# Attention scores of a head pair: two 64-row tiles in place of one stacked 96-row operand

### Which function is being tuned?

```python
scores = jnp.einsum('bhqd,bhkd->bhqk', q, k) / jnp.sqrt(jnp.float32(dk))
scores = jnp.where(mask, scores, jnp.float32(-1000000000.0))
prob = jax.nn.softmax(scores, axis=-1)
out = jnp.einsum('bhqk,bhkd->bhqd', prob, v)
...
return out @ Wo + bo
# stage 2 ends in x + (relu(x @ W1 + b1) @ W2 + b2), stage 3 in a layer norm
```

### What was edited?

Each head of a pair gets its own 64 of the 128 rows (its 16 x 3 part rows and the rows of its maximum lie interleaved, the rest is constant), and its own matmul tile there. k_first, the signs and ScalarE's `set_k_first` are gone. Both row maxima of a pair are taken by the fused add-and-maximum, each bank gets its own bias in `lay_bias`, and a step goes by groups of two slots: bias for both, then the score matmuls of unit b in turns with the turned ones of the other unit. The lag between the two is 15 slots, so that the two lie in different tiles. The count of blocked keys moves from ps_o to ps_d, bias_a gets a second buffer, and most positions in AT move. `weigh_values` goes by quarters, `ffn_out` by halves.

```diff
-LAG = 14
+LAG = 15
...
 AT = {
-    "pe_turn_sums": (3, 3), "dve_normalise": (3, 3), "pe_turn_ctx": 5, "act_take_ctx": 5,
...
+    "pe_weigh": (10, 10, 0, 2), "act_take_sums": (11, 2), "pe_count": 2, "dve_some": 2,
+    "act_max_hi": (8, 0), "dve_max_lo": (9, 1), "pe_turn_max": (10, 4), "act_take_max": (10, 4),
+    "pe_q": 4, "dve_take_q": 4, "act_part_q": 5, "pool_lo_q": 5, "pe_k": 6, "act_take_k": 6, "act_part_k": 7, "pool_lo_k": 8,
+    "pe_v": 14, "act_take_v": 2, "act_x_hi": 15, "pool_x_lo": 15, "pool_bias": 1, "pool_hand_over": 2, "pool_bias_a": 10,
+    "pe_turn_sums": (8, 4, 4), "dve_normalise": (8, 4, 4), "pe_turn_ctx": (10, 6, 6), "act_take_ctx": (10, 6, 6),
+    "pe_project_out": (12, 8, 8), "dve_residual": (12, 8), "dve_norm": 8, "pool_rstd": 9, "dve_norm_out": (12, 14, 15),
+    "pe_hidden": (10, 10, 12, 12), "act_relu": (10, 10, 12, 12), "dve_ffn_residual": (15, 15),
 }
...
+def tile_of(slot):
+
+    return slot % 2
...
+def of_tile(slot):
+    return slice(TILE * tile_of(slot), TILE * (tile_of(slot) + 1))
...
+                sp.dma_start(q_stack[j][a.p][MAX_ROW::MAX_STEP].bitcast(F32), zero_rows[:]).then_inc(stack_ready[j][a.p], 16)
...
                     for c in places:
-                        sp.dma_start(stack[j][a.p][2 * HEAD * c:2 * HEAD * (c + 1)].bitcast(F32),
+                        sp.dma_start(stack[j][a.p][c::ROW_STEP].bitcast(F32),
                                      parts[:, part, j, :].bitcast(F32)).then_inc(stack_ready[j][a.p], 16)
...
+            def scores(b, slot, q):
+                j, rows = block_of(slot), of_tile(slot)
+                last = mm(ps_s[slot % 2][:, q * TOKENS:(q + 1) * TOKENS],
+                          q_stack[j][b.p][rows, pair_of(slot), q * P:(q + 1) * P],
+                          k_stack[j][b.p][rows, pair_of(slot), :], start=(q == 0), stop=(q == HALVES - 1),
+                          skip_group_check=True, tile_position=(TILE * tile_of(slot), 0))
+                if q == HALVES - 1:
+                    last.then_inc(s_mm, 1)
...
+            def lay_bias(c, slot):
+
...
+                reached(pe, exp_done, c, HEADS, slot - 1)
...
+                mm(ps_t[slot % 2][:], ident16[:], bias_c[c.p][:].rearrange("p t q -> p (t q)"), start=True, stop=False,
+                   skip_group_check=True)
+
+            def scores_less_max(c, slot, k):
+                j, rows = block_of(slot), of_tile(slot)
+                if k == 0 and slot % BLOCK_SLOTS == 0:
                     landed(pe, m_ready[j], c, 16)
...
+                last = mm(ps_t[slot % 2][:, k * TOKENS:(k + 1) * TOKENS],
+                          k_stack[j][c.p][rows, pair_of(slot), k * P:(k + 1) * P],
+                          q_stack[j][c.p][rows, pair_of(slot), :], start=False, stop=(k == HALVES - 1),
+                          skip_group_check=True, tile_position=(TILE * tile_of(slot), 0))
...
             def step(e, a, b, c, d):
-                for k in range(HEADS):
...
+                for k in range(0, HEADS, 2):
...
+                    for o in range(2):
+                        of, slot = turned(b, c, k + o)
+                        if of.valid:
+                            lay_bias(of, slot)
+                    for o in range(2):
+                        of, slot = turned(b, c, k + o)
+                        if b.valid:
+                            scores_ready(b, k + o)
+                        for i in range(HALVES):
+                            if b.valid:
+                                scores(b, k + o, i)
+                            if of.valid:
+                                scores_less_max(of, slot, i)
...
-                place = (block_of(slot), second(slot), pair_of(slot))
                 apart(dve, dve_passed)
-                if second(slot):
-                    nc.vector.tensor_reduce(mx[b.p][:, :, place[0], place[1], place[2]],
-                                            ps_s[slot % 2][:].rearrange("p (t q) -> p t q", t=HALVES),
-                                            AXIS.X, ALU.max).then_inc(max_set, 2)
-                    return
                 for q in range(HALVES):
...
-            def set_k_first(b, j):
-
-                landed(act, stack_ready[j], b, STACK_COPIES)
...
-                nc.scalar.activation(k_first[j][b.p][0:STACK_ROWS], k_second[j][b.p][0:STACK_ROWS].bitcast(F32),
-                                     ACT.Copy, scale=only_first[:, 0:1]).then_inc(k_first_set, 1)
```

More of the change, by code:

```diff
@@ L34 @@
 PARTS = 3
-HALF_ROWS = PARTS * HEAD
-STACK_ROWS = 2 * HALF_ROWS
-MAX_ROWS = STACK_ROWS + 4
+TILE = 64
+ROW_STEP = TILE // HEAD
+MAX_STEP = TILE // 2
+MAX_ROW = PARTS
 BLOCKS = 2
@@ L217, in build @@
         ident16 = sb("ident16", [P, P], BF16)
-        bias_a = sb("bias_a", [P, HALVES, TOKENS], BF16)
+        bias_a = two("bias_a", [P, HALVES, TOKENS], BF16)
         qf = sb("qf", [P, HALVES, TOKENS])
@@ L224, in build @@
         q_stack = [two(f"q_stack_{j}_", [P, BLOCK_PAIRS, TOKENS], F32R) for j in range(BLOCKS)]
-        k_first = [two(f"k_first_{j}_", [P, BLOCK_PAIRS, TOKENS], F32R) for j in range(BLOCKS)]
-        k_second = [two(f"k_second_{j}_", [P, BLOCK_PAIRS, TOKENS], F32R) for j in range(BLOCKS)]
+        k_stack = [two(f"k_stack_{j}_", [P, BLOCK_PAIRS, TOKENS], F32R) for j in range(BLOCKS)]
         mx = two("mx", [P, HALVES, BLOCKS, 2, BLOCK_PAIRS])
@@ L408, in count_blocked, with project @@
                 reached(pe, bias_a_set, a, 1, 1)
-                reached(pe, k_out, a, HALVES, HALVES, back=1)
                 if d.valid:
-                    reached(pe, sums_out, d, BLOCKS, BLOCKS)
+                    reached(pe, d_done, d, 1, 1, back=1)
                 for k in range(HALVES):
-                    last = mm(ps_o[:, TOKENS:2 * TOKENS], ones[:], bias_a[:, k, :], start=(k == 0), stop=(k == HALVES - 1))
+                    last = mm(ps_d[0][:, TOKENS:2 * TOKENS], ones[:], bias_a[a.p][:, k, :], start=(k == 0), stop=(k == HALVES - 1))
                 last.then_inc(count_mm, 1)
             passes = [(k, left, right) for left, right in ((0, 0), (0, 1), (1, 0)) for k in range(HALVES)]
[L418 to L423, removed]
+            def project(to, stationary, moving, done):
+                for m in range(HALVES):
+                    for i, (k, left, right) in enumerate(passes):
+                        last = mm(to[:, m * TOKENS:(m + 1) * TOKENS], stationary[:, left, k, m * P:(m + 1) * P],
+                                  moving[:, right, k, :], start=(i == 0), stop=(i == len(passes) - 1))
+                last.then_inc(done, 1)
             def weights_ready(a, c):
@@ L427, in weights_ready, with project_q, project_k, project_v @@
                     pe.wait_ge(w_lo_late if a.stage else w_lo_first, 3 * max(a.stage - 1, 0) + "qkv".index(c) + 1)
[L429 to L452, removed]
+            def project_q(a):
+                weights_ready(a, "q")
+                reached(pe, x_lo, a, 2, 1)
+                reached(pe, v_out, a, 1, 1, back=1)
+                project(ps_a, w[a.stage % 2]["q"], xq_parts, q_mm)
+            def project_k(a):
+                weights_ready(a, "k")
+                reached(pe, x_lo, a, 2, 2)
+                reached(pe, m_out, a, BLOCKS, BLOCKS, back=2)
+                project(ps_o, w[a.stage % 2]["k"], xkv_parts if a.stage else xq_parts, k_mm)
+            def project_v(a):
+                weights_ready(a, "v")
+                reached(pe, q_out, a, HALVES, HALVES)
+                reached(pe, m_out, a, BLOCKS, 1, back=1)
+                project(ps_a, xkv_parts if a.stage else xq_parts, w[a.stage % 2]["v"], v_mm)
+            def scores_ready(b, slot):
                 j = block_of(slot)
@@ L460, in scores @@
                     reached(pe, max_set, b, 2 * HEADS, 2 * HEADS + 2 * slot - 2, back=1)
[L461 to L467, removed]
+            def scores(b, slot, q):
[6 more added lines that the diff above has]
+                    last.then_inc(s_mm, 1)
             def turn_max(c, j, a):
+                to = ps_o if j else ps_a
                 reached(pe, max_lo, c, BLOCKS, j + 1)
-                to = ps_o if j else ps_a
                 if j == 0:
@@ L517, in weigh_values @@
+            def weigh_values(c, quarter, ahead):
+                j, g = divmod(quarter, 2)
+                reached(pe, exp_done, c, HEADS, 4 * (quarter + 1))
+                if quarter == 0:
                     reached(pe, v_out, c, 1, 1)
@@ L521, in weigh_values, with turn_sums @@
                 reached(pe, sums_out, c, BLOCKS, j)
-                for g in range(2):
-                    for k in range(HALVES):
-                        for i in range(4):
-                            last = mm(ps_o[32 * i:32 * i + 32, g * TOKENS:(g + 1) * TOKENS],
-                                      v_c[c.p][:, k, BLOCK_SLOTS * j + 4 * g + i, :],
-                                      probs[:, j, 4 * g + i, k * TOKENS:(k + 1) * TOKENS],
```

(138 more changed lines are left out.)

92 lines of the change are left out of this document (29 added, 63 removed).

### What does the profiler show before the change?

How to read it: one execution, slowest core, us unless ns; L and a number is a source line. 1 busy time by engine, 2 the same in 40 slices (tenths; PEclk the granted TensorE clock), 3 DMA queues, 4 the chain that set the end, 5 groups by cost and what they waited for, 6 DMA issues and landing times.

```text
span 713.8 us, 16547 instructions
## 1 busy us (share of the span) xinstructions
PE 664.4 (93%) x5249; PEld 561.7 (79%) x5328; DVE 405.5 (57%) x1323; ACT 434.1 (61%) x859; POOL 260.4 (36%) x289
## 2 busy tenths in 40 slices
PE   3479999999999999999999999999999999999882
PEld 3467878787878888888888888888888878887652
DVE  3357676666766673535353635262625877787732
ACT  3337677766777784646464756565656776776550
POOL 4744545423452361313131513131313563553111
PEclk9779999999999999999999999999999999999998
DMA  3654655539554662424252515153525455745001
GB/s 109 110 100 106 178 121 120 106 94 256 122 119 121 136 157 44 117 49 113 45 113 47 136 46 134 50 130 53 134 50 139 111 127 132 173 80 107 17 31 45
DMA packets 83428, 74.53 MB, mean 104 GB/s; under 512 B 16048, under 2 KB 82480, under 8 KB 83360
## 3 DMA queue, kind: packets, MB, share of 16 engines
q1 hardware_dynamic: 79696, 67.93, 42.1%
q10 hardware_dynamic: 2544, 3.21, 1.5%
q0 software_dynamic: 1120, 2.53, 1.2%
HBM read 28.69 MB, written 6.29 MB: 49 GB/s over the span
## 4 chain that ended last, share of the span: by engine, by line
PE 81%; DVE 4%; issue 4%; DMA 4%; POOL 3%; ACT 2%; SPq 1%; ACTq 0%; POOLq 0%; DVEq 0%
PE ps_s L463 13%; PE ps_t L507 13%; PE ps_o L525 12%; PE ps_a L420 8%; PE ps_d L591 8%; PE ps_d L580 8%; PE ps_o L420 4%; PE ps_d L554 4%; PE ps_t L503 3%; PE ps_d L537 3%; DVE ps_s L685 2%; PE ps_d L561 2%; DMA q_stack<-m_rows 2%; PE ps_d L544 1%; SPq L347 1%
## 5 line engine op out<-in xcount | busy, mean ns | idle before, releaser
L876 ACT ACTIVATE probs<-ps_t 128x512 f32<-128x512 f32 x384 | 228.2, 598 | 179.1 <-PE ps_t L507 176.8
L685 DVE CUSTOM_DVE_ANT_0 ps_s<-ps_s,bias 128x256 f32<-128x256 f32 x384 | 155.8, 449 | 133.2 <-PE ps_s L463 132.6
L679 DVE TENSOR_REDUCE mx<-ps_s 128x2 f32<-128x512 f32 x192 | 132.4, 690 | 112.6 <-PE ps_s L463 111.8
L507 PE MATMUL ps_t<-q_stack,k_first 100*128 100x256 f32 x384 | 114.6, 381 | 4.6 <-DMA q_stack<-m_rows 4.6
L463 PE MATMUL ps_s<-k_second,q_stack 96*128 96x256 f32 x384 | 93.3, 325 | 7.6 <-DVE mx L685 7.5
L525 PE MATMUL ps_o<-probs,v_c 128*32 128x256 f32 x1536 | 92.8, 382 | 1.1 <-ACT probs L876 0.7
L463 PE MATMUL ps_s<-k_first,q_stack 96*128 96x256 f32 x384 | 85.9, 306 | 7.9 <-ACT k_first L849 7.3
L974 POOL TENSOR_TENSOR q_parts<-qf,q_parts 128x512 fp32r<-128x512 f32 x24 | 30.6, 1274 | 146.1 <-ACT q_parts L842 146.0
L463 PEld LDWEIGHTS ps_s<-k_first,q_stack 96*128 96x128 f32 x384 | 60.0, 192 | 29.3 <-issue 21.6
L507 PEld LDWEIGHTS ps_t<-q_stack,k_first 100*128 100x128 f32 x384 | 76.7, 200 | 5.2
L507 PE MATMUL ps_t<-q_stack,k_second 100*128 100x256 f32 x384 | 79.3, 288 | 0.3 <-ACT probs L876 0.3
(11 more groups left out here) (112 smaller groups left out, 1026.7 us busy)
## 6 DMA issues: line engine op xcount, KB each, us to landing
q_stack<-q_parts SPq DMA_DIRECT2D x144, 128.0 KB, 3.2
k_second<-k_parts SPq DMA_DIRECT2D x144, 128.0 KB, 3.8
x_wait<-res SPq DMA_DIRECT2D x16, 256.0 KB, 2.8
xq<-x_wait SPq DMA_DIRECT2D x16, 256.0 KB, 3.0
xkv<-in_ctx SPq DMA_DIRECT2D x16, 256.0 KB, 4.1
res<-x_wait SPq DMA_DIRECT2D x16, 256.0 KB, 2.8
raw<-in_mask SPq DMA_DIRECT2D x16, 256.0 KB, 4.2
xq<-in_x SPq DMA_DIRECT2D x16, 128.0 KB, 2.6
```

Of the source, the lines that this page charges most:

```text
L507: last = mm(ps_t[slot % 2][:, k * TOKENS:(k + 1) * TOKENS], k_stack[0:MAX_ROWS, pair_of(slot), k * P:(k + 1) * P], q_stack[j][c.p][0:MAX_R ...
L679: nc.vector.tensor_reduce(mx[b.p][:, :, place[0], place[1], place[2]], ps_s[slot % 2][:].rearrange("p (t q) -> p t q", t=HALVES), AXIS.X, ...
L685: nc.vector.tensor_tensor_reduce(at, at, bias[b.p][:, q], 1.0, -HUGE, ALU.add, ALU.max, mx[b.p][:, q, place[0], place[1], place[2]:place[2 ...
L876: nc.scalar.activation(probs[:, block_of(slot), slot % BLOCK_SLOTS], ps_t[slot % 2][:], ACT.Exp, scale=SCALE).then_inc(exp_done, 1)
```

### How fast was the old version?

| | before |
|---|---|
| median of 3 runs, us | 717.16 |
| profiled execution, us | 715.61 |
| its span, us | 713.8 |
| granted TensorE clock, mean | 0.982 |
| PE busy, us (share of the span) | 664.4 (93%) |
| PEld (weight loads) busy, us | 561.7 (79%) |
| DVE busy, us | 405.5 (57%) |
| ACT busy, us | 434.1 (61%) |
| POOL busy, us | 260.4 (36%) |

### What was expected?

The prediction took TensorE, busy 93% of the span, as the bound. Overlap of 92 us less 41 us of extra bias gave a 51 us gain: 717 - 51 + 15 for waits - a few = about 677 us, range 640 to 728.

### What happened to the run time?

The edit cost 10.2% of the run time.

The kernel became slower: 789.75 us median (788.87 to 792.93, 4 runs) against 716.7 us (715.02 to 719.67) for the kernel before, measured beside it, a ratio of 1.102 with a 95% interval of 1.097 to 1.107. The profiled execution after has a span of 791.1 us at a mean granted clock of 0.962.

What follows compares the result with a forecast made beforehand.

Steps and rivals of the forecast that it cites:

- those waits: Two-slot groups without a projection or other burst wait for VectorE; 15 us allowed, together with changes between full and half-height matmuls.
- The overlap of row tiles: Score and turned-score matmuls on rows 0-63 and 64-127 overlap as column tiles do; about 92 us goes.
- the extra bias: Bias laid once per head, not per pair: 192 more 512-column matmuls of about 0.21 us, 41 us more for TensorE.
- The prediction's own remark: A group of two slots costs VectorE about 1.7 us and TensorE about 1 us, so some groups wait for VectorE.
- VectorE's extra work: Row maxima: 192 reductions of 0.69 us become pairs of about 0.86 us, 33 us more on an engine 57% busy.
- The strongest other side: Row tiles do not overlap, or each shape change stalls TensorE: about 755 us; chance of slower 0.16.

### Why was the prediction wrong?

The prediction was 677 us, 40 us faster; the kernel was 73 us slower. It had counted 51 us less work for TensorE, and 15 us for waits and changes of height together. In the profiled executions TensorE was 28 us longer busy (692.6 for 664.4) and 49 us longer idle (98.5 for 49.4).

**The main cause: a wait of TensorE that the new order of the work exposes.** The change moved the weighing of the first block of heads (the product of its probabilities with v) from slot 8, ahead of the turned maxima (TensorE's transposes of the row maxima), to the group of slot 10, behind them. TensorE took its work in the order of the program: it stood 1.6 us on average in each of 24 units for VectorE's last part of the maxima, 39.4 us in all, where it had stood 0.6 us, and began the weighing, which needs none of it, only behind the transposes (442.50 us, behind 442.18). With only these transposes put behind the weighing the wait fell to 5.0 us and the kernel took 747.3 us (29 us over before instead of 73), with all the work of the change still in it. The prediction allowed "15 us for those waits and for changes between full and half-height matmuls". That is the step that failed first: it counted waits from VectorE's and TensorE's totals per group, and did not go through the new order of issue to see what stands in front of each wait.

**The overlap of row tiles: it happens, but what it was to gain was mis-sized.** The step was to take 92 us off for overlap and add 41 us for the extra bias: 51 us gained. Matmuls on the two halves of the rows do overlap: score and turned score start within 0.01 us, as the column tiles had led me to expect. The Trainium skill (TensorEngine Tiling (Array Packing), Tiling Modes) says that different tiles can load weights and multiply in parallel; the trace agrees, by that 0.01 us. But a group also changes height twice, and on the kernel with the maxima behind the weighing each change shows in two starts. Going in, the first score starts 0.31 us behind the second bias matmul, where two bias matmuls are 0.21 us apart, and the second pair of row-tiled matmuls 0.22 us behind the first (427.03, 427.25), where 0.12 us is usual. Going out, the next full-height matmul starts 0.20 us behind the last score (427.49, 427.69) instead of 0.12, and the one behind it 0.32 us later instead of 0.21. That is about 0.2 us a change and 0.4 us a group, or 0.4 x 192 groups = 77 us, an estimate from these starts, for which the sum had no term but the 15 us shared with the waits. The Trainium skill (the same page and section) says that a change of tiling mode drains TensorE; the trace agrees, with about 0.2 us a change.

So this second step failed as well: TensorE's sum was -92 + 41 + 77, about 26 us more and not 51 less. Its busy time measured 28 us more, some of it at the lower clock of the end, and 16 us more with the maxima moved. In a step of the stage with the FFN, at the full clock, the same terms give 8 x (-0.48 + 0.21 + 0.4), about 1 us more, and its busy time there went from 35.4 to 36.4 us. With every score matmul over the full height, and the maxima moved, the kernel took 754.4 us in one run, 40 us over before in place of 29: row tiles gave about 11 us of the 92.

**TensorE's work was not what counted in many groups.** The prediction took TensorE as the bound throughout, which was nearly so before (no idle time in a step with the FFN). After the change it was not: with half of the bias matmuls left out, 41 us of TensorE's work, the kernel took 777.9 us, 13 us less in distance to the kernel before, and with the maxima already moved 735.1 us, 8 us less (one run each). The prediction's own remark, that a group costs VectorE 1.7 us and TensorE about 1 us, said this; it got too few microseconds. The Trainium skill (the same page, Performance Considerations, PSUM Bottleneck) warns that tiling speeds up TensorE and not what empties PSUM; the trace agrees in kind, for with half of the bias left out (and the maxima moved) TensorE's waits for the row maxima on VectorE rose from 6.0 to 16.8 us and for the exponential on ScalarE from 9.8 to 15.2 us.

**VectorE's extra work was rightly seen as no bound.** 33 us more of row maxima were forecast as work for an engine with time to spare; VectorE did 39 us more in all. With half of the row maxima taken by the plain reduction again, the kernel took 780.4 us in one run: 11 us came back, 7 of them in the last stretch (from the last projection of q to the end), where TensorE waited as long as before (24.6 and 24.4 us) but ran at a granted clock of 0.96 in place of 0.86.

**The strongest other side named half of what happened.** It gave 755 us for row tiles that do not overlap, or for changes of shape that stall TensorE. The tiles do overlap; the changes of shape do stall TensorE, by about 0.4 of the 0.48 us a group that overlap gives. The wait for the maxima, the larger part of the loss, was not in it.

**What stays open.** With the maxima behind the weighing 29 us remain over the kernel before. In the profiled executions TensorE is then 16 us longer busy and 18 us longer idle than before the change. Moving turn_ctx (the transposes of the normalised output) behind the projection of k gave 1 us, inside the intervals. Leaving out half of the bias on that kernel gave 8 us of 41, with 18 us returning as waits for VectorE and ScalarE; how the waits divide between the groups of two slots and the end of the program was not isolated. The cheaper row maximum was not run on that kernel, so VectorE's share in what remains is not known. Part of the 73 us goes with a lower granted clock at the end: the same 535 matmuls kept TensorE busy 67.6 us at 0.86, 64.0 us at 0.91 (maxima moved) and 60.6 us at 0.96 (plain reductions). What lowers the clock there is not shown.

### What carries over to other kernels?

When a change moves work on an engine that issues in order, list for every wait what is issued between the event's cause and the wait: a long piece of independent work belongs there, and moving it one position behind the wait can cost more than a faster operation brings. Count what row tiling costs at each change of height, and keep the stretches of one height long. A cheaper operation helps only in groups where its engine is the one waited for; take the same work out and see whether time or waits change.

### What did the runs show of the hardware that was not expected?

- A change between full-height and half-height matmuls cost TensorE about 0.2 us each way, in two starts of about 0.1 us more each, so 0.4 us in every group of two slots (1.30 us against the 0.9 us that full overlap would leave of 1.38).
- The copies into the stacks became lighter for the DMA: the hardware queue q1 took 42.1% of the 16 engines' span before for 67.93 MB in 79,696 packets, about 300 us for each engine, and 26.6% after for 68.72 MB in 80,656, about 210 us. The rows of a copy now go to every fourth of the 128 partitions and no longer to 32 neighbouring ones; that this is the reason was not tested by itself.
- The mean granted clock of the last stretch, between the levels of 1.2 and 2.4 GHz, was 0.86 of full speed after the change, 0.91 with the maxima moved and 0.97 with turn_ctx moved too, against 0.96 before. TensorE's idle time in the stretch does not order these: it was 24.4 us at 0.86 and 24.6 us at 0.96 (plain reductions), 21.1 us at 0.91 and 21.5 us at 0.97.
